# Routed attention: light attention interleaved with the coordinate descent, heavy attention staggered over batches

**Profile.** How to read it: one execution, slowest core, us unless ns; L and a number is a source line. 1 busy time by engine, 2 the same in 40 slices (tenths; PEclk the granted TensorE clock), 3 DMA queues, 4 the chain that set the end, 5 groups by cost and what they waited for, 6 DMA issues and landing times.

```text
span 2186.2 us, 34242 instructions
## 1 busy us (share of the span) xinstructions
PE 1869.7 (86%) x12130; PEld 1327.5 (61%) x12130; DVE 1158.7 (53%) x3009; ACT 884.8 (40%) x1939; POOL 415.5 (19%) x561
## 2 busy tenths in 40 slices
PE   6976175999999999980999995777999998779998
PEld 5753053686776876760577784665666665247776
DVE  7746764564664655657566558774333333242223
ACT  3434321664664655643344343331222221533443
POOL 3332001341441432430000005540000001100000
PEclk9978565999999999995899997996999999779999
DMA  6200000000000000000000001210000000000000
GB/s 238 92 22 0 0 1 0 1 2 1 2 1 1 2 1 1 1 1 0 1 1 0 0 0 62 74 61 30 15 15 29 14 14 0 1 20 20 19 19 19
DMA packets 11336, 42.82 MB, mean 20 GB/s; under 512 B 3424, under 2 KB 3552, under 8 KB 10720
## 3 DMA queue, kind: packets, MB, share of 16 engines
q1 hardware_dynamic: 11232, 41.44, 5.6%
HBM read 40.39 MB, written 1.05 MB: 19 GB/s over the span
## 4 chain that ended last, share of the span: by engine, by line
PE 71%; issue 11%; DVE 10%; POOL 4%; ACT 3%; DMA 0%; DVEq 0%; POOLq 0%; SPq 0%; ACTq 0%
PE psum L2064 10%; PE psum L1439 7%; PE psum L1393 7%; PE psum L1400 6%; PE psum L2045 5%; PE psum L2047 5%; PE psum L2052 5%; PE psum L1367 3%; PE psum L1736 2%; PE psum L1717 2%; PE psum L622 2%; DVE xn L238 1%; PE psum L1407 1%; PE psum L1448 1%; PE psum L1373 1%
## 5 line engine op out<-in xcount | busy, mean ns | idle before, releaser
L1344 POOL TENSOR_SCALAR work<-work 128x589 f32<-128x589 f32 x256 | 191.2, 761 | 390.5 <-DVE work L1549 390.5
L2064 PEld LDWEIGHTS psum<-work 128*128 128x128 f32 x2048 | 237.5, 192 | 26.8 <-issue 26.8
L1544 DVE TENSOR_SCALAR_CACHE_REDUCE work<-psum 128x589 f32<-128x589 f32 x256 | 190.9, 766 | 111.7 <-PE psum L1393 111.7
L2064 PE MATMUL psum<-work 128*128 128x128 f32 x2048 | 237.7, 275 | 0.0
L1493 ACT ACTIVATE work<-work 128x589 f32<-128x589 f32 x256 | 200.3, 790 | 50.7 <-DVE work L1544 50.2
L2093 ACT ACTIVATE work<-psum 128x512 f32<-128x512 f32 x128 | 76.4, 597 | 247.0 <-PE psum L2047 247.0
L1393 PE MATMUL psum<-work 64*128 64x384 f32 (+1 forms) x1024 | 161.9, 434 | 3.4 <-DVE work L1544 3.4
L2159 DVE TENSOR_TENSOR work<-work,psum 128x512 f32<-128x512 f32 x128 | 88.0, 688 | 133.4 <-ACT work L2093 133.1
L1439 PE MATMUL psum<-work 128*64 128x128 f32 (+1 forms) x2560 | 154.2, 275 | 0.7 <-DVE work L1555 0.4
L1439 PEld LDWEIGHTS psum<-work 128*64 128x64 f32 (+1 forms) x2560 | 138.8, 136 | 17.5 <-issue 16.1
L1400 PE MATMUL psum<-ident,work 128*128 128x128 f32 x1024 | 139.2, 279 | 0.0
(11 more groups left out here) (338 smaller groups left out, 3213.1 us busy)
## 6 DMA issues: line engine op xcount, KB each, us to landing
work<-in_bias_dram SPq DMA_DIRECT2D x32, 616.0 KB, 3.8
work<-in_experts_dram SPq DMA_DIRECT2D x8, 768.0 KB, 4.2
work<-in_experts_dram SPq DMA_DIRECT2D x8, 514.0 KB, 3.6
mats<-in_mats_dram SPq DMA_DIRECT2D x1, 2560.0 KB, 13.3
mats<-in_mats_dram SPq DMA_DIRECT2D x1, 2048.0 KB, 18.1
rows<-in_rows_dram SPq DMA_DIRECT2D x1, 1160.0 KB, 7.8
x<-in_x_dram SPq DMA_DIRECT2D x1, 1024.0 KB, 5.5
out_dram<-x SPq DMA_DIRECT2D x4, 256.0 KB, 2.2
```

The source lines that it names most:

```text
L1344: pool.tensor_scalar(probs, probs, rec_a[:, d % T, j:j + 1], 1.0, ALU.mult, ALU.mult)\
L1544: dve.tensor_scalar(pr_a[:, d % T, j, :], psum[:, scores_at(j)], -1.0, None, ALU.mult, ALU.min, accum_out=nm_a[:, d % T, j:j + 1]).then_in ...
L2064: ins_ = pe.matmul(bank(4 + i % 2)[:, t * P:t * P + P], h_m[:, i % 2, f, t * P:t * P + P], wts[:, e, off + f * P:off + f * P + P], start=( ...
```

**Starting point.**

| | us |
|---|---|
| median of 3 runs | 2192.34 |
| profiled execution | 2188.01 |
| its span | 2186.2 |
| TensorE busy | 1869.7 (86%) |
| VectorE busy | 1158.7 (53%) |
| ScalarE busy | 884.8 (40%) |
| GpSimd busy | 415.5 (19%) |
| TensorE's share of the chain that ended last | 71% |

**Computes.**

```python
def coor_descent(s, k):                      # 50 iterations over the 512 tokens
    def body(_, ab):
        a, b = ab
        a = EPS * (logk - logsumexp((s + b) / EPS, axis=-1, keepdims=True))
        b = -relu(s + a)
        return (a, b)
    ...
    return exp((s + a + b) / EPS)
def route(x, routing_token, num_tokens):     # 128 queries, 256 keys and values
    scores = coor_descent(einsum('bnd,d->bn', x, routing_token), k)
    sel_scores, sel_idx = top_k(scores, num_tokens)
    ...
def light_local_attn(x, ...):                # 8 heads of 64, windows of 128 tokens
    q, k, v = win(q) * SCALE, win(k), win(v)
    attn = softmax(einsum('bwhid,bwhjd->bwhij', q, k))
    out = einsum('bwhij,bwhjd->bwhid', attn, v)
    ...
    return out @ wo
def heavy_attn(xq, context, scores_kv, ...): # the 128 routed queries on the 256 routed keys
    ...
    v = v * scores_kv[:, None, None, :, None]
    attn = softmax(einsum('bhid,bhjd->bhij', q, k))
    ...
```

**Modification.** The descent is no longer run alone: its 48 iterations are placed between the units of light attention of the first three batches. A unit of light attention is now one window with all eight heads, sixteen units in all, and the twelve projections of the next batch are spread over the four units of a batch. The two heads of a pair lie on different row halves in the score matmuls, and on different column halves in the attention-times-values matmuls, which now write the transposed output directly. The probabilities are divided by their sums on GpSimd before they are turned; GpSimd also builds the one-hot matrices. Heavy attention of all four batches follows, with the ranking, gathering and projecting of batch b+1 between the steps of batch b. The scores of a row are spread once to PSUM and ranked from there. All loops over batches are unrolled.

```diff
+            def normalise(u):
+                slot, n = (u % 3, HF) if u < UL else ((u - UL) % 2, HF // 2)
+                probs = pr_l[:, slot, :].rearrange("p (h k) -> p h k", h=n)
+                pool.wait_ge(l_rec, u + 1)
+                pool.tensor_tensor(probs, probs, rec_l[:, slot, 0:n].unsqueeze(2).to_broadcast([P, n, HF * P // n]),
+                                   ALU.mult).then_inc(l_norm, 1)
+
...
+
+            for u in range(UL):
+                normalise(u)
+                if u == 13:
+                    place(0, 0)
+            place(0, 1)
...
+                for i in range(NBF):
+                    for j in range(2):
+                        at = slice(DH * j, DH * j + DH)
+                        ins_ = pe.matmul(bank(2 * (u % 2) + j)[:, i * P:i * P + P],
+                                         q_l[at, b % 2, i, w * P:w * P + P], k_l[at, b % 2, i, w * P:w * P + P],
                                          start=True, stop=True)
-                    else:
...
+                    if u >= T and u % T == 1:
+                        pe.wait_ge(l_added, u // T)
+                if 2 * u + j >= 1:
+                    pe.wait_ge(l_pT, 2 * u + j)
+                for i in range(NBF):
+                    ins_ = pe.transpose(bank(4)[:, i * P:i * P + P], pr_l[:, u % 3, (j * NBF + i) * P:(j * NBF + i + 1) * P],
...
+                    pe.wait_ge(l_oT, u)
+                for i in range(NBF):
+                    for j in range(2):
+                        h = 2 * i + j
+                        ins_ = pe.matmul(bank(5)[DH * j:DH * j + DH, i * P:i * P + P],
+                                         v_l[:, b % 2, w, h * DH:h * DH + DH], pT_l[:, u % 2, j, i * P:i * P + P],
+                                         start=True, stop=True)
+                ins_.then_inc(l_av, 1)
...
+                item(0, n)
+            for u in range(UL + 3):
+                b, w = divmod(u, T)
+                if u < UL:
+                    scores(u)
+                if u >= 3:
+                    av(u - 3)
+                if 2 <= u < UL + 2:
+                    turn_half(u - 2, 0)
+                if b + 1 < B:
+                    item(b + 1, 3 * w)
+                if 2 <= u < UL + 2:
+                    turn_half(u - 2, 1)
+                if b + 1 < B:
+                    item(b + 1, 3 * w + 1)
+                    item(b + 1, 3 * w + 2)
+                if b >= 1 and w == 2:
+                    light_out(b - 1)
+                if u == 12:
+                    turn_scores()
+                    spread(0, 0)
+                if u == 14:
+                    spread(0, 1)
+                if u == 15:
+                    gather(0, 0)
+                if u == 16:
+                    spread(1, 0)
+                if u == 17:
+                    routed_keys(0)
+                    gather(0, 1)
+            routed_values(0)
+            turn_place(0)
+            routed_queries(0)
+            for b in range(B):
+                more = b + 1 < B
+                heavy_scores(b, 0)
+                heavy_scores(b, 1)
+                if more:
+                    spread(b + 1, 1)
+                    gather(b + 1, 0)
+                heavy_turn(b, 0)
+                if more:
+                    routed_keys(b + 1)
+                heavy_turn(b, 1)
+                if b + 2 < B:
+                    spread(b + 2, 0)
+                heavy_av(b, 0)
+                if more:
+                    routed_values(b + 1)
+                heavy_av(b, 1)
+                if more:
+                    gather(b + 1, 1)
+                    turn_place(b + 1)
+                heavy_out(b)
+                if more:
+                    routed_queries(b + 1)
+                spread_out(b)
 
...
-                if u < UL:
-                    dst = o_l[:, w, :].rearrange("p (i r e) -> p i r e", r=2, e=DH)[:, :, u % 2, :]
-                else:
-                    j = u - UL
-                    four = oh[:, (j // 2) * 4 * DH:(j // 2 + 1) * 4 * DH]
-                    dst = four.rearrange("p (i r e) -> p i r e", r=2, e=DH)[:, :, j % 2, :]
-                dve.tensor_tensor(dst, bank(6)[:, 0:n * DH].rearrange("p (i e) -> p i e", i=n),
-                                  rec_l[:, u % 2, 0:n].unsqueeze(2).to_broadcast([P, n, DH]), ALU.mult)\
-                    .then_inc(l_o.sem, 1)
...
+            for u in range(UL + 2):
+                b, w = divmod(u, T)
+                more = b + 1 < B
+                if u >= 2:
+                    copy_pT(u - 2, 0, u % 2, 4)
+                if u < UL:
+                    probs(u, 0, 2)
+                if u >= 2:
+                    copy_pT(u - 2, 1, u % 2, 4)
+                if more and 3 * w < NQK:
+                    evacuate(b + 1, 3 * w)
+                if u < UL:
+                    probs(u, 2, 5)
+                if more and 3 * w + 1 < NQK:
+                    evacuate(b + 1, 3 * w + 1)
+                if u < UL:
+                    probs(u, 5, HF)
+                if more and 3 * w + 2 < NQK:
+                    evacuate(b + 1, 3 * w + 2)
+                if w == 3 and b < ROUNDS:
+                    descent_log(2 + b, (ROUND - 1) % 2, k_ln[:, 1:2])
+                    if b + 1 < ROUNDS:
+                        descent_exp(3 + b, bias=k_exp[:, 1:2])
+                    else:
...
+            for b in range(B):
+                more = b + 1 < B
+                heavy_probs(b, 0)
+                heavy_probs(b, 1)
+                if more:
+                    take_keys(b + 1)
+                heavy_copy(b, 0)
+                if more:
+                    copy_keys(b + 1)
+                heavy_copy(b, 1)
+                if more:
+                    take_values(b + 1)
+                heavy_oT(b)
+                if more:
+                    take_queries(b + 1)
+
...
+            def descent_steps(r, first, past):
+                if first == 0:
+                    dve.wait_ge(d_exp.sem, d_exp.at(1, 2 + r))
+                for i in range(first, past):
+                    total = d_sum[:, (i - 1) % 2:(i - 1) % 2 + 1] if i else k_col[:, 1:2]
+                    step(dve.scalar_tensor_tensor(out=junk[0:R8, :], in0=d_e[:, :], scalar=total, in1=k1,
+                                                  op0=ALU.min, op1=ALU.mult, accum_out=d_sum[:, i % 2:i % 2 + 1]))
+                if past == ROUND:
+                    dve.sem_inc(d_total.sem, 1)
+
...
+            def max_of(u):
+                dve.wait_ge(l_scores, u + 1)
+                slot, s, n = (u % 3, u % 2, HF) if u < UL else ((u - UL) % 2, (u - UL) % 2, HF // 2)
+                dve.tensor_reduce(nm_l[:, slot, 0:n], bank(2 * s, 2).rearrange("p (h k) -> p h k", h=n), X, ALU.max,
+                                  negate=True).then_inc(l_max, 1)
+
...
+            descent_start()
+            for n in range(NQK, NI):
+                evacuate(0, n)
+            PARTS = ((0, 6), (6, 11), (11, 15), (15, 16))
+            EARLY = {12: (0, 0), 13: (0, 0), 14: (0, 1), 15: (0, 1), 16: (1, 0), 17: (1, 0)}
+            for u in range(UL + 3):
+                b, w = divmod(u, T)
+                if 1 <= u <= UL:
+                    invert(u - 1)
+                if u < UL:
+                    max_of(u)
+                if b < ROUNDS and w == 3:
+                    descent_steps(b, *PARTS[w])
+                if u >= 3:
+                    copy_oT(u - 3)
+                if b + 1 < B:
+                    for n in range(max(3 * w, NQK), 3 * w + 3):
+                        evacuate(b + 1, n)
+                if b >= 1 and w == 2:
+                    add_light(b - 1)
+                if b < ROUNDS and w < 3:
+                    descent_steps(b, *PARTS[w])
+                if b < ROUNDS and w == 3:
+                    descent_turn(b)
+                if u == 12:
+                    weights()
+                if u in EARLY:
+                    for t in range(2 * (u % 2), 2 * (u % 2) + 2):
+                        rank(*EARLY[u], t)
+            for b in range(B):
+                more = b + 1 < B
+                max_of(heavy_unit(b, 0))
+                max_of(heavy_unit(b, 1))
+                if b >= 1:
+                    add_heavy(b - 1)
+                if more:
+                    rank(b + 1, 1, 0)
+                invert(heavy_unit(b, 0))
+                if more:
+                    rank(b + 1, 1, 1)
+                invert(heavy_unit(b, 1))
+                if more:
+                    rank(b + 1, 1, 2)
+                    rank(b + 1, 1, 3)
+                if b + 2 < B:
+                    for t in range(T):
+                        rank(b + 2, 0, t)
+                route_out(b)
+            add_heavy(B - 1)
 
         W2, W3 = 3 * FF, 2 * FF + NF
         mw = carve({"w": 2 * W2, "h": 2 * NF * S, "sg": 2 * S, "acc": NT * D, "y": 2 * T * D, "lg": NT * 16, "pr": NT * 16,
```

(247 more changed lines are left out.)

417 lines of the change are left out of this document (136 added, 281 removed).

**Predicted.** VectorE was taken to bound the descent and TensorE the batch bodies; light about 140 us plus heavy about 100 make 240 for 332, 92 to 97 us less. Predicted 2097 us, between 2066 and 2132.

**After the run.** The kernel now needs 4.0% less time.

The kernel takes 2104.81 us (median of 4 runs, 2102.93 to 2106.05), the kernel before 2192.12 in the same comparison: a ratio of 0.9598, 95% interval 0.9581 to 0.9614, so 88 us less by the ratio and 87 by the medians. The profiled execution's span fell by 85.0 us, from 2186.2 to 2101.2.

A forecast was written before the change was run, and what follows sets the result against it.

The forecast's parts named there:

- The stages bounded by different engines: Routed attention: VectorE bounds the descent, TensorE the batch bodies; iterations, 33 us on VectorE, go between light units.
- TensorE's work: Routed attention stage: pairing heads and no longer turning outputs cut TensorE's total to near 195 us instead of 270.
- 0.059 us for each values instruction: Values matmuls: 0.143 us each before; self-attention, with two heads on two column halves, takes 0.059 each.
- The sum of the loops: New attention loops: they won't reach TensorE's 195 us; light about 140 us and heavy about 100, so 240 for 332.
- the first twelve units: Light attention units carrying the descent's iterations: estimated 7.5 us each.
- the last four units with the drain: Light units after the first twelve, to the end of the light part: estimated 5.5 us each, drain included.
- heavy attention with its lead-in: Four heavy batches after the light units, with what leads into them: about 100 us.
- A heavy batch: Heavy attention: near 20 us of TensorE work a batch, which should run at 24 us.
- The first projections: Start of the new stage, ahead of the light units: estimated 13 us.
- the old stage as 332 us: Routed attention in the kernel before, from 984 to 1316: 332 us, to become 240.
- The 76 us: Descent with the spreading and first ranking in the kernel before: 76 us that stop standing alone.
- The way to a slower kernel: Routed stage: waits between five engines hold TensorE's clock near 0.55, 195 us become about 355, kernel about 2220; slower 0.03.

**Why the prediction was nearly right.**

**Main cause, shown.** The kernel became 88 us faster for two reasons that nearly add. TensorE does the same attention in less time, because two heads of 64 share the array in pairs and the values are now the weights: with the heads of one half ahead of those of the other and the probabilities as the weights again, the time rises by 40 us (2141.08). And the descent runs beside light attention: with it put ahead again, the time rises by 30 us (2136.19). With both undone it rises by 68 (2168.72).

**Not isolated.** The remaining 20 us were not divided by a run. With both undone, TensorE is still busy 23 us less than in the kernel before, and the traces name three pieces. The scores take 37.1 us for 54.5, since the order of that run keeps a part of the pairing (the heavy ones 8.4 for 18.1); so the 40 us may be less than all that the pairing is worth. Turning the outputs, 12.4 us, is gone, and spreading the scores takes 8.9 us for 15.1, which lay in the stretch at the lower clock. These are 36 us of busy time; other groups, such as the turning of the probabilities (34.5 for 30.7), take longer. One-hot matrices on GpSimd were not tried alone; building them takes 762 ns each there, where VectorE took 316, on an engine that is idle for 70% of the stage.

**The stages bounded by different engines.** I forecast that descent and light attention would overlap because VectorE fills the one and TensorE the other. That held: 42 of the 48 iterations, about 34 us of VectorE's time, cost 6 to 10 us beside the light units: that much shorter is the kernel without them. Alone, the descent holds the second unit back by 41.7 us, and the units after it win back 14.

**TensorE's work, mis-sized.** I put the stage's TensorE time near 195 us instead of 270; it is 206.3. I took 0.059 us for each values instruction from the self-attention stage; they take 0.072 here (27.7 us for 384), which is 5 of the 11 us; what makes the rest stays open.

**The sum of the loops.** I forecast 7.5 us for each of the first twelve units; they take 7.7 (91.9 us), and two of the steps in them came out near: 1.2 us for the maximum (I put 1.3) and 1.9 for the normalisation (2.1). For the last four units with the drain, and heavy attention with its lead-in, I forecast 137 us together; they take 134, but divided otherwise, 50 and 83 for 37 and 100: two misses that nearly cancel, since the first ranking, gather and routed projections run between the last light units. A heavy batch takes 21.6 us (64.8 from the first to the fourth) where I put 24.

**The steps that failed.** The first projections are done 18.3 us after the stage's start and not 13: they take 12.3, but begin at 989.9, when GpSimd's and ScalarE's normalised tokens have come, a wait that the descent had hidden. And I counted the old stage as 332 us, to 1316; its last addition ends at 1312.4, where the next normalisation begins, so 3.6 us of it were not there to win. (The 76 us that I gave to the descent, spreading and first ranking were also too many: TensorE began the first batch's projections 69 us in, at 1053.2.) 244 in place of 240, and 328 in place of 332, make the 8 us between 2097 and 2104.81.

**The way to a slower kernel.** I feared that the waits between the engines would hold TensorE's clock near the descent's 0.55 and make the kernel slower. It is 0.96 over the stage. The fear was sound for heavy attention: with its batches one after another instead of staggered, the clock falls to 0.77 there, and the kernel takes 2147.98 us. That staggering is no gain over the kernel before, which ran its heavy units in one pipeline with the light ones (TensorE busy 245 of 256 us); I read it as what pays for taking them apart, which is argued, not shown.

**What to carry to other kernels.**

Put a chain that one engine runs alone (here 48 dependent steps on VectorE) between the units of a stage that another engine bounds, and look at where its steps stand in that engine's order: those ahead of a value that others wait for cost time. Where a matmul's contraction or output is 64 wide, make the small operand the weights, let neighbours lie on different halves, and choose the place so that the result comes out in the layout that the next step needs. Count what the old long stage was hiding; it comes into the open when the stage goes.

**What the runs showed of the hardware that was not expected.**

Two heads on different halves of the array gain from each other also when they don't alternate. Eight scores instructions of one half alone took 1.08 us in the kernel before; eight of one half straight ahead of eight of the other take 1.64 us for the sixteen, and alternated they take 1.09. For the heavy scores of 256 columns, two heads of each half, the order makes almost no difference (8.0 us alternated, 8.4 not, for 64 instructions), but with the two halves in separate units they took 18.1.

Idle time costs TensorE twice: with the heavy batches one after another it idles 8.7 of 37 us, its granted clock is 0.77 in place of 1.00, and nearly the same work (148 instructions for 154) takes 28.3 us in place of 20.7.
